# Two of sixteen state products per chunk made by GpSimd, ahead, in SBUF; the output bias added by ScalarE

### Which function is being tuned?

```python
xc = silu(conv1d(xi) + conv_b)                      # 256 inner channels
dbl = xc @ W_x                                      # delta rank 8, B: 16, C: 16
delta = softplus(dr @ dt_w + dt_b)
A = -exp(A_log)                                     # 256 x 16
def step(h, (d_t, B_t, C_t, x_t)):                  # 64 tokens of a window
    h = exp(d_t[:, :, None] * A) * h + (d_t * x_t)[:, :, None] * B_t[:, None, :]
    return h, einsum('nds,ns->nd', h, C_t)
y = (y + xc * D) * silu(z)
out = y @ W_out + b_out + x                         # residual
```

### What was edited?

GpSimd makes the product of unit 5 after its own product of unit 2, and that of unit 9 after unit 6, into one new SBUF buffer `HX`, from the rows of B and from `REST`, the SBUF tile that holds `delta*x` before its copy to PSUM. VectorE skips its product for these two units and scans straight from `HX`. ScalarE waits for both products before it overwrites `REST`. The matmul that added the output bias is gone; ScalarE adds the bias where it writes the residual back, from a [128, 1] column.

```diff
+AHEAD = {2: 5, 6: 9}
...
+        HX = sb("h_in_ahead", [128, SG, CH])
...
             def project_out(n):
-                nc.tensor.matmul(PF[:, 0, :], out_b[:], ones_row[:], start=True, stop=False)
-                nc.tensor.matmul(PF[:, 0, :], ident[:], windows(X[:, cols(n)]).rearrange("p h n w -> p n h w"), start=False, stop=False)
+                nc.tensor.matmul(PF[:, 0, :], ident[:], windows(X[:, cols(n)]).rearrange("p h n w -> p n h w"), start=True, stop=False)
...
                 if v == 10:
+                    if busy:
+                        ahd.n += len(AHEAD)
+                        act.wait_ge(ahead_done, ahd.value())
                     act.wait_ge(plus_done, pls.next())
...
-                nc.scalar.copy(windows(X[:, cols(n)]), by_window(PF[:, 0, :])).then_inc(added, 1)
+                nc.scalar.activation(windows(X[:, cols(n)]), by_window(PF[:, 0, :]), ACT.Identity, bias=out_b[:, 0:1]).then_inc(added, 1)
...
-                    dve.wait_ge(scanned, scn.value())
-                    rows = ROWS_BC[:, g % RING, 0].rearrange("p (k t) -> p k t", k=SG)
-                    nc.vector.tensor_tensor(HB[:], rows, DTX[:, h, :].unsqueeze(1).to_broadcast([128, SG, CH]), ALU.mult).then_inc(hb_done, 1)
+                    fed = HX if v in AHEAD.values() else HB
+                    if fed is HB:
+                        dve.wait_ge(scanned, scn.value())
+                        rows = ROWS_BC[:, g % RING, 0].rearrange("p (k t) -> p k t", k=SG)
+                        nc.vector.tensor_tensor(HB[:], rows, DTX[:, h, :].unsqueeze(1).to_broadcast([128, SG, CH]), ALU.mult).then_inc(hb_done, 1)
...
-                    dve.wait_ge(hb_done, hbd.next())
+                    if fed is HB:
+                        dve.wait_ge(hb_done, hbd.next())
+                    else:
+                        dve.wait_ge(ahead_done, ahd.next())
...
-                    nc.vector.tensor_tensor_scan(flat(HS[:, v % RING]), flat(DA[:, v % RING]), flat(HB[:]), 0.0, ALU.mult, ALU.add).then_inc(scanned, 1)
+                    nc.vector.tensor_tensor_scan(flat(HS[:, v % RING]), flat(DA[:, v % RING]), flat(fed[:]), 0.0, ALU.mult, ALU.add).then_inc(scanned, 1)
...
+            def product_ahead(u):
+                g, h = u // DH, u % DH
+                pool.wait_ge(bc_loaded[g % RING], bcl[g % RING].value(16 * (g // RING + 1)))
+                pool.wait_ge(dx_done, dxd.value())
+                rows = ROWS_BC[:, g % RING, 0].rearrange("p (k t) -> p k t", k=SG)
+                nc.gpsimd.tensor_tensor(HX[:], rows, REST[:, h, :].unsqueeze(1).to_broadcast([128, SG, CH]), ALU.mult).then_inc(ahead_done, 1)
...
                     nc.gpsimd.tensor_tensor(HC[:, v % RING], HS[:, v % RING], rows, ALU.mult).then_inc(hc_done, 1)
+                    if v in AHEAD:
+                        product_ahead(AHEAD[v])
                     if more:
                         softplus(v, 1 - q)
```

More of the change, by code:

```diff
@@ L681, in __init__ @@
         self.A = sb("l2_A", [128, DH * NS])
-        self.vec, self.out_b = sb("l2_vec", [128, 22]), sb("l2_out_b", [1, C])
+        self.vec, self.out_b = sb("l2_vec", [128, 22]), sb("l2_out_b", [C, 1])
         self.l1_in, self.l2_in = sem("l1_in"), sem("l2_in")
@@ L871, in mamba @@
         ident, avg, centre, skip, Am, vec, out_b = m.ident, m.avg, m.centre, m.skip, m.A, m.vec, m.out_b
-        ones_row = sb("ones_row", [1, CH])
         XSQ = RSTD = sb("x_sq_rstd", [128, CH])
@@ L892, in mamba @@
         bc_stored, bc_loaded = sem("bc_stored"), [sem(f"bc_loaded{i}") for i in range(RING)]
+        ahead_done = sem("ahead_done")
         hb_done, da_done, scanned, hc_done, acc_mm = (sem(n) for n in ("hb_done", "da_done", "scanned", "hc_done", "acc_mm"))
@@ L1023, in _ @@
             cen, var, vln, cvm, zm, bcm, dpm, ab, ex, pls, dld, scf = (Tally() for _ in range(12))
-            dxd, hbd, lsd, gt, opm = Tally(), Tally(), Tally(), Tally(), Tally()
+            dxd, hbd, lsd, gt, opm, ahd = Tally(), Tally(), Tally(), Tally(), Tally(), Tally()
             act.wait_ge(zeroed, ZEROED)
@@ L1075, in front @@
                     if busy:
-                        hbd.n += UNITS
+                        hbd.n += UNITS - len(AHEAD)
                         act.wait_ge(hb_done, hbd.value())
@@ L1114, in _ @@
             chunks(act, chunk, [(cen, 1), (var, 1), (vln, 1), (cvm, DH), (zm, DH), (bcm, 1), (dpm, 1), (ab, 1), (ex, 1), (pls, 1), (dld, 1),
-                                (scf, UNITS), (dxd, 1), (hbd, UNITS), (lsd, 1), (gt, 1), (opm, 1)])
+                                (scf, UNITS), (dxd, 1), (hbd, UNITS - len(AHEAD)), (lsd, 1), (gt, 1), (opm, 1), (ahd, len(AHEAD))])
             residual(NCH - 1)
@@ L1119, in _ @@
         def _(dve):
-            fill = [(TN[:, :, 0:KC - 1], 0.0), (vec[:, 0:1], 1e-5), (vec[:, 12:13], -1.0), (vec[:, 13:14], 1.0), (BCD[32:64, :], 1.0), (ones_row[:], 1.0)]
+            fill = [(TN[:, :, 0:KC - 1], 0.0), (vec[:, 0:1], 1e-5), (vec[:, 12:13], -1.0), (vec[:, 13:14], 1.0), (BCD[32:64, :], 1.0)]
             fill += [(DA[:, s].rearrange("p k (n t) -> p (k n) t", n=NW)[:, :, 0:1], 0.0) for s in range(RING)]
@@ L1129, in _ @@
             bcl = [Tally() for _ in range(RING)]
-            hbd, da, scn, hcf, accd = Tally(), Tally(), Tally(RING), Tally(), Tally(RING)
+            hbd, ahd, da, scn, hcf, accd = Tally(), Tally(), Tally(), Tally(RING), Tally(), Tally(RING)
             def normalise():
@@ L1164, in _ @@
             normalise()
-            chunks(dve, chunk, [(rsd, 1), (dtx, 1), (hbd, UNITS), (da, UNITS), (scn, UNITS), (hcf, UNITS),
+            chunks(dve, chunk, [(rsd, 1), (dtx, 1), (hbd, UNITS - len(AHEAD)), (ahd, len(AHEAD)), (da, UNITS), (scn, UNITS), (hcf, UNITS),
                                 (accd, UNITS)] + [(t, 16 * GR // RING) for t in bcl])
@@ L1170, in _ @@
         def _(pool):
-            scn, accf, lsd, lnd, rst, dld = Tally(RING), Tally(), Tally(), Tally(), Tally(), Tally()
+            scn, accf, lsd, lnd, rst, dld, dxd = Tally(RING), Tally(), Tally(), Tally(), Tally(), Tally(), Tally()
+            bcl = [Tally() for _ in range(RING)]
             def softplus(v, q):
@@ L1186, in softplus @@
                     nc.gpsimd.tensor_tensor(REST[:], DEL[:, q], XC[:, q], ALU.mult).then_inc(dx_done, 1)
+            def product_ahead(u):
[4 more added lines that the diff above has]
+                nc.gpsimd.tensor_tensor(HX[:], rows, REST[:, h, :].unsqueeze(1).to_broadcast([128, SG, CH]), ALU.mult).then_inc(ahead_done, 1)
             def chunk(i, q, back, more, more2):
+                dxd.n += 1
                 for v in range(UNITS):
@@ L1193, in chunk @@
                     nc.gpsimd.tensor_tensor(HC[:, v % RING], HS[:, v % RING], rows, ALU.mult).then_inc(hc_done, 1)
+                    if v in AHEAD:
+                        product_ahead(AHEAD[v])
                     if more:
                         softplus(v, 1 - q)
+                for t in bcl:
+                    t.n += 16 * GR // RING
             for v in range(UNITS):
                 softplus(v, 0)
-            chunks(pool, chunk, [(scn, UNITS), (accf, UNITS), (lsd, 1), (lnd, 1), (rst, 2), (dld, 1)])
-ZEROED = 6 + RING
+            chunks(pool, chunk, [(scn, UNITS), (accf, UNITS), (lsd, 1), (lnd, 1), (rst, 2), (dld, 1), (dxd, 1)] + [(t, 16 * GR // RING) for t in bcl])
+ZEROED = 5 + RING
 H3 = 8
@@ L1502, in more_arrays @@
                                        col(g("L2_conv_ln_g")), col(g("L2_conv_ln_b")), halves("conv_w")], axis=1)
-    arrays["l2_out_b"] = np.reshape(g("L2_conv_b_out"), (1, C))
+    arrays["l2_out_b"] = np.reshape(g("L2_conv_b_out"), (C, 1))
     w3 = np.reshape(g("L3_conv_qkv_w"), (H3, 3, HC3, C))
```

### What does the profiler show before the change?

One profiled execution on the slowest core, in us unless ns is written; L12 is line 12 of the kernel. 1 busy time (PEld: TensorE's weight loads), 2 busy tenths in 40 slices (PEclk: granted clock), 3 DMA queues, 4 the chain that ended last, 5 costly groups with the idle time before them and its releaser, 6 DMA issues. The chain is left out here.

```text
span 6112.8 us, 97915 instructions
## 1 busy us (share of the span) xinstructions
PE 5535.4 (91%) x25004; PEld 1894.2 (31%) x25004; DVE 5191.9 (85%) x6554; ACT 4386.8 (72%) x6914; POOL 4962.7 (81%) x3376
## 2 busy tenths in 40 slices
PE   5999999999999999999999999678888888888868
PEld 2222232222232222232222222233333333333335
DVE  7888887888888888888788887479999999999986
ACT  3888877888877788878788877566666666666633
POOL 2999988999988999989899999167878778787751
PEclk8999999999999999999999999789999999999999
DMA  1000000000000000000000000034444444444421
GB/s 67 0 1 1 0 1 1 1 1 0 1 1 0 1 1 0 1 1 0 1 1 0 1 1 0 4 122 143 143 145 145 142 143 144 145 145 142 142 73 56
DMA packets 80501, 293.39 MB, mean 48 GB/s; under 512 B 6725, under 2 KB 8560, under 8 KB 79728
## 3 DMA queue, kind: packets, MB, share of 16 engines
q1 hardware_dynamic: 78988, 289.68, 13.9%
q10 hardware_dynamic: 1252, 0.64, 0.0%
HBM read 279.81 MB, written 10.49 MB: 47 GB/s over the span
## 5 line engine op out<-in xcount | busy, mean ns | idle before, releaser
L371 POOL TENSOR_TENSOR prob_sums<-prob_sums,probs 128x512 f32<-128x512 f32 x2560 | 3261.2, 1274 | 276.0 <-ACT probs L509 79.3
L399 DVE TENSOR_REDUCE block_max<-ring 128x1 f32<-128x512 f32 x4096 | 2571.7, 685 | 463.9 <-PE ring L549 446.4
L509 ACT ACTIVATE probs<-scores,qk_scale 128x512 f32<-128x512 f32 x4096 | 2522.9, 687 | 604.0 <-PE scores L569 593.7
L1193 POOL TENSOR_TENSOR l_state_c<-l_state,l_bc_rows 128x1024 f32<-128x1024 f32 x512 | 1204.6, 2362 | 381.8 <-DVE l_state L1158 381.8
L582 PE MATMUL out_acc<-probs,v_tiles 128*32 128x512 f32 x8192 | 1418.2, 602 | 76.1 <-POOL prob_sums L371 74.6
L569 PE MATMUL scores<-q_stack,k_stack 98*128 (+1 forms) x4096 | 1422.4, 383 | 39.5 <-DVE q_stack L420 21.3
L549 PE MATMUL ring<-k_stack,q_stack 96*128 96x512 f16 x4096 | 1407.1, 384 | 7.4 <-DVE k_stack L410 7.2
L583 PE MATMUL out_acc<-probs,ones_sq 128*1 128x512 f32 x2560 | 1242.9, 591 | 0.0
L1158 DVE TENSOR_TENSOR_SCAN l_state<-l_decay,l_h_in 128x1024 f32<-128x1024 f32 x512 | 1170.2, 2285 | 16.7
L974 PE MATMUL l_y_acc<-l_state_c,l_ident 128*128 128x512 f32 x2048 | 1007.4, 629 | 172.3 <-POOL l_state_c L1193 172.3
L1090 ACT ACTIVATE l_decay<-l_delta,l_A 128x504 f32<-128x504 f32 x1024 | 668.3, 706 | 345.7 <-DVE l_state L1158 193.5
(11 more groups left out here) (222 smaller groups left out, 3945.3 us busy)
## 6 DMA issues: line engine op xcount, KB each, us to landing
l_bc_rows<-l_bc_dram SPq DMA_DIRECT2D x256, 1024.0 KB, 5.3
x_all<-in_x SPq DMA_DIRECT2D x4, 2048.0 KB, 15.2
out<-out_tile SPq DMA_DIRECT2D x32, 256.0 KB, 2.0
l_bc_dram<-l_bc_rank SPq DMA_DIRECT2D x32, 64.0 KB, 4.9
conv_wt<-in_l_wt SPq DMA_DIRECT2D x1, 576.0 KB, 22.7
conv_wr<-in_l_wr SPq DMA_DIRECT2D x1, 576.0 KB, 4.2
qk_w<-in_qk_w ACTq DMA_DIRECT2D x1, 256.0 KB
l_w_in<-in_l_w_in SPq DMA_DIRECT2D x1, 256.0 KB
```

The source lines that it names most:

```text
L371: nc.gpsimd.tensor_tensor(PA[:, q, :], src(0) if i == 0 else PA[:, q, :], src(e), ALU.add).then_inc(sum_done, 1)
L399: nc.vector.reduce_max(M8[:, n % DT, n // DT:n // DT + 1], bank, AX.X).then_inc(free, 1)
L509: nc.scalar.activation(P[:, j % NP, e % 2, :], S[:, e % SBANKS, :], ACT.Exp, scale=t.qk_scale[:, 1:2]).then_inc(exp_done, 1)
L1193: nc.gpsimd.tensor_tensor(HC[:, v % RING], HS[:, v % RING], rows, ALU.mult).then_inc(hc_done, 1)
```

### How fast was the old version?

| | before |
|---|---|
| median of 3 runs | 6111.14 us (6108.68 to 6115.98) |
| the profiled execution, its own time / its span | 6114.66 us / 6112.8 us |
| VectorE busy, whole span | 5191.9 us (85%) |
| GpSimd busy, whole span | 4962.7 us (81%) |
| ScalarE busy, whole span | 4386.8 us (72%) |
| TensorE busy, whole span | 5535.4 us (91%) |
| mean granted TensorE clock | 0.969 of full speed |

### Faster or slower?

Run time went down by 0.86%.

The changed kernel takes 6060.0 us (median of 4 runs, 6058.19 to 6062.19) against 6111.36 us before (median of 4 runs): a ratio of 0.9914, 95% interval 0.9899 to 0.9929, so 43 to 62 us faster. The forecast was 6086 us: the way was right, and the gain, 51 us, was twice the 25 us forecast.

The account below looks back on a forecast made before the run. The prediction took VectorE as the bound (98% busy in the middle layer): 2.5 us shed per chunk, less waits at the second fed scan and gate, leaves about 0.8 us, 25 us in all: 6086 us, 8 in 10 between 6030 and 6118.

Parts of the forecast that it names:

- What VectorE sheds: VectorE in the middle layer: two products of 1.23 us per chunk leave with their idle time, 2.5 us, 78 us over 31 chunks.
- The bias part: Bias matmul and other form of the residual copy: on engines with slack, worth nothing.
- That scan and GpSimd product hold each other up: Fed scans and GpSimd products, all inputs in SBUF: one waits for the other, expected at 7 in 10.
- of 2.5 us about 0.8 us is left, 25 us over the kernel: Per chunk on VectorE: after waits at the second fed scan and the gate, about 0.8 us gain remains, giving 6086 us.
- a wait of 0.9 us at the second fed scan: Second fed scan of a chunk: GpSimd is late and still in a product, so VectorE waits 0.9 us.
- one of 0.85 us at the gate: End of a chunk: GpSimd's queue ends 2.3 us later, so the gate waits 0.85 us for last product and matmuls.
- No blocking at all: Fast rival: fed scans and GpSimd products never wait for each other, 6035 us, chance 3 in 10.
- The slow way: GpSimd wins at both fed scans, about 3.2 us lost against 2.5 gained per chunk, 6131 us; slower by over 0.2%: 0.18.

### Why was the prediction right in its mechanism and wrong in its size?

**Main cause of the measured outcome.** Two VectorE products fewer per chunk are worth 2.47 us where VectorE is the bound (with both simply left out, and nothing put in their place, a chunk took 56.26 us instead of 58.73 and the kernel 6032.1 us). The change gets 1.49 us of this, 57.24 us per chunk and 6060.0 us. The other 0.98 us is lost because the two scans fed from the new buffer (the fed scans, of units 5 and 9) read both inputs from SBUF, and such a scan and a GpSimd product hold each other up: with these scans reading PSUM, and all of GpSimd's extra work kept, the kernel took 6033.9 us and a chunk again 56.26 us.

**What VectorE sheds.** The prediction put it at 2.5 us per chunk, 78 us in all, from two products of 1.23 us and their gaps of 0.03. It measured 2.47 us and 79.8 us. The sum is right, in part by luck: a skipped product brings the next scan 1.38 us nearer and not 1.26, and about 0.3 us per chunk goes to short waits of the scans that the prediction did not have.

**The bias part.** Said to be worth nothing. Alone it gave 6110.2 us against 6111.9. Right.

**That scan and GpSimd product hold each other up.** Expected at 7 in 10, and shown: a GpSimd product that starts 0.16 us behind the fed scan of unit 5 takes 4.26 us instead of 2.36, the fed scan of unit 9, which meets a running product, takes 2.72 us instead of 2.27, and both go back to plain lengths when the scan reads PSUM. The Trainium skill (SBUF — State Buffer, "Who interferes with whom") says that a VectorE instruction with two SBUF inputs contends with a GpSimd instruction that reads SBUF, and that whichever issues first makes the other block. The traces agree, in both orders. The order was forecast rightly too: scan first at unit 5, GpSimd first at unit 9.

**The step that failed: "of 2.5 us about 0.8 us is left, 25 us over the kernel".** The mechanism was right; two terms of the sum were too large. The prediction took off a wait of 0.9 us at the second fed scan and one of 0.85 us at the gate, the VectorE operation that closes a chunk and needs the chunk's last sums. In the trace the second fed scan loses 0.46 us (the 40 fed scans of the stretch average 2497 ns against 2266, and only every second one is longer). The gate loses the rest, 0.5 us. The kernel with the SBUF source but without GpSimd's two products, where no scan waits, has that gate loss alone: 56.75 - 56.26 = 0.49 us. (The profile shows 0.38 us of it as the gate's idle time, 7.6 us in 20 gates. The rest is that a gate that needn't wait starts 0.08 us before the scan in front of it has ended, and that the waiting ones last 0.03 us longer.) The sum should have been 2.47 - 0.46 - 0.5 = 1.5 us, which over 31 chunks is 46 us and not 25.

Both waits were too large by 0.35 to 0.45 us, and one input fits them: the prediction had GpSimd lose a whole scan, 2.3 us, at each hold. At the first it loses 1.9 us (4.26 - 2.36; 4.25 us in the kernel with less load). 0.16 us of the difference is that the product starts 0.16 us behind the scan, and 0.2 us that it ends 2.15 us after the scan's end where a free one takes 2.36. At the second hold it loses 1.97 us (4.33 - 2.36). Each wait is what is left of such a delay after the queue's slack, so an error of about 0.4 us in the delay shows in full in the wait. Together they took 0.7 us out of a 1.5 us gain. That this one input is the whole of the excess was worked out from these rows, not run by itself.

**What is left.** 31 x 1.49 = 46 us lie between the first gate and the last, while the medians differ by 51 us. In the profiled executions the first gate comes 5.2 us earlier than before. Of this, 2.2 us are gained between the Mamba block's first normalisation and the first gate, and can be the first chunk's own gain. The other 3.0 us stand before the block (the normalisation starts at 3978.4 us instead of 3981.4); in the profiled executions of this study it starts anywhere between 3976.4 and 3985.6 us, though what runs before it is nearly the same in all, so these 3 us can't be credited to the change.

**The rivals.** No blocking at all was priced at 6035 us. With the two scans reading PSUM, where nothing is held, the kernel measured 6033.9, so that price was right and the condition false. The slow way, in which GpSimd also wins the start against the first fed scan (6131 us), did not occur: that scan needs no wait for the scan before it and starts 0.08 us before that one has ended (4548.07 against 4548.15), while the product of unit 4 waits for this end and starts at 4548.23. From the start of this scan to that of the product it was 0.16 us in all 32 chunks.

### What carries over to other kernels?

When work moves to GpSimd, look at where its output lands. Here a VectorE scan had one input in PSUM and then had both in SBUF, and with this it took part in an exclusion that it was free of before, which kept 0.98 of 2.47 us per chunk. To price it, step through the two queues with the hold as measured (here 1.9 us behind a scan of 2.27 us), and ask of each hold whether the queue behind it has slack before its next reader. An instruction can be held without any idle time being shown, so compare minimum, median and maximum lengths, not only idle time and waits.

### What did the runs show of the hardware that was not expected?

A held instruction shows its wait in its own length, not as idle time before it: the fed scans, all of one shape, had 2265 ns at least and 2778 at most, GpSimd's products 2334 and 4357. The minimum, median and maximum length in ns of all 64 fed scans and all 512 products after:

```profile
L1167 DVE TENSOR_TENSOR_SCAN l_state<-l_decay,l_h_in_ahead x64: 2265/2492/2778, 4031.9 to 5822.9; 128x1024 f32<-128x1024 f32 x64
```

```profile
L1211 POOL TENSOR_TENSOR l_state_c<-l_state,l_bc_rows x512: 2334/2356/4357, 4017.6 to 5847.4; 128x1024 f32<-128x1024 f32 x171
```

The GpSimd median stays at 2356 ns, since only two in sixteen are held (64 of the 512 took over 4.2 us). And a hold by a scan of 2.27 us, met 0.16 us after its start, cost GpSimd 1.9 us: the product was finished 2.15 us after the scan, where a free one takes 2.36. About 0.2 us of it thus seems to pass during the hold; which part of the product that is, no run here tells.
